# The odd heads of batches 2 and 3 shifted and summed by VectorE in every pass of the loop

## What was changed

In every pass with attention, the odd heads of the second pair of batches (2 and 3) now take the form that `last` had. ScalarE takes the even heads of batch 2, copies the first latent, takes the even heads of batch 3, and then one exponential of 512 columns in place. VectorE shifts those scores in step 2, behind the maxima, and sums their rows in step 4, ahead of both inverses. The waits on the semaphores of shift and sum count one per pass.

```diff
@@ -553,19 +553,21 @@
                 if groups[-1] == 2 * BLK - 1:
                     last.then_inc(exp_done, 1)
 
-            def exp_even(u, half):
-
-                act.wait_ge(max_ready, TB * u + 2 * half + 1)
-                for b in (2 * half, 2 * half + 1):
+            def exp_even(u, half, batches=(0, 1)):
+
+                if batches[0] == 0:
+                    act.wait_ge(max_ready, TB * u + 2 * half + 1)
+                for b in [2 * half + b for b in batches]:
                     for g in range(0, 2 * BLK, 2):
                         cols = slice(g * S, (g + 1) * S)
                         at = b % 2 * TILE + g // 2 * S
                         last = act.activation(prob[:, b, cols], s_bank[2 * half][:, at:at + S], ACT.Exp,
                                               bias=rowmax[:, b, g:g + 1], accum_out=rowsum[:, b, g:g + 1])
-                last.then_inc(exp_done, 1)
-
-            def exp_shifted(half):
-                act.wait_ge(sc_shifted, half + 1)
+                if batches[-1] == 1:
+                    last.then_inc(exp_done, 1)
+
+            def exp_shifted(u, half, last=False):
+                act.wait_ge(sc_shifted, u + 1 + (half if last else 0))
                 act.activation(odd_probs(half), odd_probs(half), ACT.Exp).then_inc(exp_done, 1)
 
             def copy_prob_t(u, b, free=False):
@@ -652,11 +654,10 @@
                 u, v = t - 1, t - 2
                 for n in range(UNITS):
                     if n == 4 and attention:
-                        exp(u, 2, range(BLK))
+                        exp_even(u, 1, (0,))
                         copy_latent(t, 0)
-                        exp(u, 2, range(BLK, 2 * BLK))
-                    if n == 5 and attention:
-                        exp(u, 3)
+                        exp_even(u, 1, (1,))
+                        exp_shifted(u, 1)
                     if 5 <= n <= 6 and attention:
                         copy_prob_t(u, n - 5)
                     if n == 11 and more:
@@ -721,13 +722,13 @@
                 tanh(v, 0)
                 high_hidden(v, 0)
                 exp_even(u, 0)
-                exp_shifted(0)
+                exp_shifted(u, 0, last=True)
                 tanh(v, 1)
                 exp_even(u, 1)
                 copy_prob_t(u, 0)
                 high_hidden(v, 1)
                 tanh(v, 2)
-                exp_shifted(1)
+                exp_shifted(u, 1, last=True)
                 tanh(v, 3)
                 copy_prob_t(u, 1)
                 high_hidden(v, 2)
@@ -853,11 +854,11 @@
                 dve.tensor_tensor(odd_probs(half), s_bank[2 * half + 1][:].rearrange("p (b i l) -> p b i l", b=2, l=S),
                                   top, ALU.add).then_inc(sc_shifted, 1)
 
-            def sums(u, half):
+            def sums(u, half, last=False):
                 dve.wait_ge(exp_done, TB * u + 2 * half + 2)
                 dve.tensor_reduce(rowsum[:, 2 * half:2 * half + 2, 1::2], odd_probs(half), AX_X,
                                   ALU.add).then_inc(sum_done, 1)
-                dve.wait_ge(sum_done, half + 1)
+                dve.wait_ge(sum_done, u + 1 + (half if last else 0))
 
             def inverses(u, b):
                 dve.wait_ge(exp_done, TB * u + b + 1)
@@ -967,13 +968,15 @@
                     if 1 <= n <= 2 and attention:
                         maxima(u, 2 * n - 2)
                         maxima(u, 2 * n - 1)
+                    if n == 2 and attention:
+                        shift(u, 1)
                     if 2 <= n <= 3 and attention:
                         inverses(u, n - 2)
                     if n == 3 and ending:
                         gate(v, 2)
                     if n == 4 and attention:
+                        sums(u, 1)
                         inverses(u, 2)
-                    if n == 5 and attention:
                         inverses(u, 3)
                     if 4 <= n <= 6 and ending:
                         gate(v, n - 1)
@@ -1018,13 +1021,13 @@
                 shift(u, 0)
                 maxima(u, 2)
                 maxima(u, 3)
-                sums(u, 0)
+                sums(u, 0, last=True)
                 inverses(u, 0)
                 inverses(u, 1)
                 shift(u, 1)
                 gate(v, 1)
                 gate(v, 2)
-                sums(u, 1)
+                sums(u, 1, last=True)
                 inverses(u, 2)
                 inverses(u, 3)
                 gate(v, 3)
```

## The program it belongs to

```python
scores = jnp.einsum('bhsr,bhlr->bhsl', q_r, k_r)
attn = jax.nn.softmax(scores, axis=-1)
ctx_c = jnp.einsum('bhsl,bld->bhsd', attn, kv_r)
...
x = x + attention(layernorm(x), ctx_512)
x = x + ffn(layernorm(x))        # silu(gate) * up, then down
```

## Baseline

| what | before |
|---|---|
| median of 3 runs | 429.11 us (428.99 to 433.49) |
| the profiled execution | 432.06 us |
| its span | 430.3 us |
| TensorE matmul (PE) busy | 397.2 us, 92% |
| TensorE weight load (PEld) busy | 350.6 us, 81% |
| VectorE (DVE) busy | 297.1 us, 69% |
| GpSimd (POOL) busy | 223.1 us, 52% |
| ScalarE (ACT) busy | 206.2 us, 48% |
| granted TensorE clock, mean | 0.98 of full speed |

### Profiler output for the unedited kernel

How to read it: one execution, slowest core, us unless ns; L and a number is a source line. 1 busy time by engine, 2 the same in 40 slices (tenths; PEclk the granted TensorE clock), 3 DMA queues, 4 the chain that set the end, 5 groups by cost and what they waited for, 6 DMA issues and landing times.

```text
span 430.3 us, 12285 instructions
## 1 busy us (share of the span) xinstructions
PE 397.2 (92%) x4549; PEld 350.6 (81%) x4549; DVE 297.1 (69%) x661; ACT 206.2 (48%) x781; POOL 223.1 (52%) x224
## 2 busy tenths in 40 slices
PE   7879959899999999999999999999999999997885
PEld 6868648787888989799888988898979988976684
DVE  3517965568667867687776876777768686666654
ACT  2346835532495039613664249413952366418614
POOL 1217854644484447635673358444763568343324
PEclk9997999899999999999999999999999999998799
DMA  7992212102200022101300031002200121011000
GB/s 278 364 281 75 75 28 62 49 26 56 58 27 26 26 67 58 27 16 39 85 25 24 24 85 49 24 24 70 57 26 18 43 59 29 22 37 39 2 26 28
DMA packets 34111, 26.21 MB, mean 61 GB/s; under 512 B 12064, under 2 KB 33440, under 8 KB 34080
## 3 DMA queue, kind: packets, MB, share of 16 engines
q1 hardware_dynamic: 27936, 20.47, 16.6%
q10 hardware_dynamic: 6144, 5.32, 4.2%
HBM read 15.28 MB, written 2.10 MB: 40 GB/s over the span
## 4 chain that ended last, share of the span: by engine, by line
PE 46%; ACT 14%; DVE 13%; issue 10%; POOL 7%; SPq 4%; DMA 4%; POOLq 0%; ACTq 0%; DVEq 0%
PE banks L1129 15%; ACT prob L551 10%; PE banks L1219 9%; PE banks L1152 7%; PE banks L1245 4%; SPq L384 4%; PE banks L1210 3%; PE banks L1260 3%; POOL q_long L447 3%; DVE qsin L817 3%; DMA q_short<-q_mixed 2%; PE banks L1197 2%; DVE tanh_g L904 2%; DVE tanh_g L907 2%; ACT tanh_g L593 2%
## 5 line engine op out<-in xcount | busy, mean ns | idle before, releaser
L1129 PE MATMUL banks<-xt,a_w 128*128 128x256 f32 x1152 | 161.0, 289 | 3.6 <-DVE a_w L926 1.9
L1129 PEld LDWEIGHTS banks<-xt,a_w 128*128 128x128 f32 x1152 | 144.9, 191 | 9.8 <-issue 4.4
L447 POOL TENSOR_TENSOR q_long<-q_long,qsin 128x512 f32<-128x512 f32 x64 | 83.1, 1298 | 99.1 <-DVE qsin L817 99.1
L551 ACT ACTIVATE prob<-banks,rowmax 128x64 f32<-128x64 f32 x224 | 68.8, 394 | 8.1 <-DVE rowmax L845 8.1
L534 ACT ACTIVATE latent<-banks 128x512 f32<-128x512 f32 (+1 forms) x39 | 20.2, 535 | 98.0 <-PE banks L1152 97.9
L817 DVE TENSOR_TENSOR qsin<-banks,ropeq 128x512 f32<-128x512 f32 x96 | 65.3, 680 | 0.0
L447 POOL TENSOR_TENSOR q_mixed<-q_mixed,qsin 128x512 f32<-128x512 f32 x32 | 41.0, 1281 | 44.1 <-DVE qsin L817 43.9
L551 ACT ACTIVATION_READ_ACCUMULATOR prob<-banks,rowmax 128x1 f32 x224 | 59.7, 289 | 0.0
L816 DVE TENSOR_TENSOR q_long<-banks,ropeq 128x512 f32<-128x512 f32 x64 | 43.9, 685 | 21.3 <-PE banks L1129 20.4
L1245 PE MATMUL banks<-x2t,gu_w 128*128 128x256 f32 x352 | 52.2, 292 | 3.4 <-DVE x2t L896 2.0
L1245 PEld LDWEIGHTS banks<-x2t,gu_w 128*128 128x128 f32 x352 | 45.1, 191 | 10.7 <-issue 5.0
(11 more groups left out here) (94 smaller groups left out, 533.7 us busy)
## 6 DMA issues: line engine op xcount, KB each, us to landing
q_short<-q_mixed SPq DMA_DIRECT2D x256, 32.0 KB, 1.9
xn<-in_x SPq DMA_DIRECT2D x8, 256.0 KB, 2.8
wq_in<-in_wq SPq DMA_DIRECT2D x8, 256.0 KB, 6.9
wq_in<-in_wo_t ACTq DMA_DIRECT2D x4, 512.0 KB, 6.5
xres<-in_x SPq DMA_DIRECT2D x8, 256.0 KB, 2.8
out_y<-y SPq DMA_DIRECT2D x16, 128.0 KB, 1.7
wkcq_in<-in_w_kc_q SPq DMA_DIRECT2D x8, 192.0 KB, 7.9
gu_in<-in_gate_up_t ACTq DMA_DIRECT2D x2, 704.0 KB, 8.6
```

The source lines that it names most:

```text
L447: pool.tensor_tensor(q, q, qsin[:, n % 2, :], ALU.add).then_inc(q_summed, 1)
L551: last = act.activation(prob[:, b, cols], s_bank[2 * (b // 2) + g % 2][:, at:at + S], ACT.Exp, bias=rowmax[:, b, g:g + 1], accum_out=rowsu ...
L1129: mm = pe.matmul(q_ps[n % 2][:, half * TILE:(half + 1) * TILE], a_w[:, ws, k, g, kind, half, :], xt[:, xs, k, :], start=(i == 0), stop=(i ...
```

## Expected

TensorE was taken to bound the loop; 0.75 us of ScalarE's lead, less what the shift eats, gave 0.6 us per pass, 3.6 us over six, so 425.5 us, 8 times in 10 between 422.8 and 428.9 us.

## On the chip

New time over old: 0.9903, so faster.

Timed beside the kernel before, 20 runs of each on the same chip: 427.44 us median (425.28 to 429.68) against 431.81 us (428.99 to 433.52). The ratio is 0.9903, 95% interval 0.9881 to 0.9925, so the change takes about 4.2 us, a little under 1%.

The account below looks back on a forecast made before the run.

Parts of the forecast that it names:

- The cause: Full passes: TensorE's wait for gate 4, 5.5 us in six, comes from its tanh standing behind ScalarE's exponentials.
- The time: Whole kernel: 3.6 us less over six passes, giving 425.5 us.
- What a pass gives: Each full pass: 0.6 us less, with the other 0.3 us of TensorE's wait for gate 4 staying.
- ScalarE's lead: ScalarE behind its exponentials: about 1.7 us earlier per pass, of which about 0.75 us reaches gate 4.
- That deduction: TensorE ahead of its wait for gate 4: the shift delays rope and latent sum, which eats into the gap.
- ScalarE's saving: ScalarE's exponentials in each pass: eight left out save 2.3 us, the long one costs 0.65 us, about 1.7 us earlier.
- VectorE's side: VectorE in each pass: shift 0.67 us, sum 0.68 us; the sum makes gate 3 and the next rope 0.6 us later each.
- The shift and the latent sum: VectorE's shift pushes a rope back some 0.3 us, and TensorE's latent sum waits for that rope.
- The way to the other side: VectorE, held at the sum, hands ropes over late; TensorE stalls, some 0.7 us per pass beyond the gain; about 433 us.
- The first pass and the final stage: First pass with attention and final stage, outside the six full passes: both keep their time.

Follow-up runs that it names:

- VectorE's half alone: Kernel before with all 32 exponentials, plus a shift and a sum of 512 columns per pass on VectorE that nobody reads; 432.05 us, ratio 0.9984.

## Afterwards

### Why the prediction was right

**The cause.** The kernel is faster because the 5.5 us in six waits of TensorE for gate 4 of the feed-forward, one in each full pass ahead of the turn (transposition) of batch 2's probabilities, shrank to 1.5 us; the six full passes together are 3.97 us shorter (275.53 to 271.56 us), out of 4.4 us between the spans. Gate 4 is a step of VectorE that waits for a tanh of ScalarE, and it had been late because that tanh stood behind ScalarE's exponentials: with eight exponentials of odd heads left out of each full pass, and nothing given to VectorE, the wait vanished and a pass fell from 46.49 to 45.38 us. With VectorE's half alone a pass stayed at 46.50 us.

**The time.** Forecast were 425.5 us from 429.11 us, 3.6 us less; measured were 427.44 against 431.81 us in 20 runs each, ratio 0.9903 (0.9881 to 0.9925), about 4.2 us less. The way and the size hold. The forecast time is 1.9 us too low because it started from the median of three runs of the kernel before, and 20 runs put that kernel 2.7 us higher.

**What a pass gives.** The forecast was 0.6 us per pass with some 0.3 us of wait left. The pass lost 0.65 us (46.49 to 45.84 us), and 0.25 us of wait stayed. The 0.6 us came partly by luck, as two errors that offset each other: 0.75 us of ScalarE's lead were to reach gate 4, a figure without a working, and 0.64 us did; and some 0.15 us were taken off (0.75 to 0.6 us) because the shift delays TensorE ahead of the gap. That deduction was not due. As long as TensorE still waits for gate 4, a small delay ahead of the gap shortens the wait and not the gain: gate 4 came 0.64 us earlier and the pass fell by 0.65 us.

**ScalarE's saving.** The exponentials of 64 columns start 0.29 us apart, so eight take 2.3 us; that step holds. The long one was counted with the 0.65 us for which it is recorded, but the next instruction starts 0.52 us behind it (215.12 to 215.64 us), so ScalarE got slightly more than was counted, 1.8 us. The Trainium skill, "ScalarE: Activation LUTs", section "What ACT_TABLE_LOAD costs", states 186 ns plus 0.833 ns per column for an activation with immediate scale and bias, and that neighbours overlap by about 93 ns. An estimate from these figures is 0.52 us for 512 columns, and the traces agree: 0.52 us in the changed kernel and 0.53 us where a second such exponential was added.

**VectorE's side.** The sum was expected to push gate 3 and the next rope (VectorE's first step on a query unit) 0.6 us back, and 0.75 us of ScalarE's lead to reach gate 4. Counted from the pass's first block of scores, gate 3 began 0.87 us later (12.23 to 13.10 us), the rope 0.83 us later (13.08 to 13.91 us), and the last step of gate 4 began 0.64 us earlier (16.20 to 15.56 us). Both delays were sized a little too small and the lead a little too large. Tanh 4 itself began only 0.66 us earlier (15.01 to 14.35 us): a copy ahead of it in ScalarE's order waited 0.79 us for TensorE, which the forecast had left out. It ended 0.30 us ahead of gate 4 all the same. What holds gate 4 now is not tanh 4 but this chain: long exponential, sum, inverses, gate 3, rope. Two runs show it. With the long exponential moved ahead of batch 3's even heads the remaining wait vanished and a pass took 45.57 us; with a second exponential of 0.53 us set ahead of it, the pass grew by 0.53 us to 46.37 us and the kernel took 432.08 us, against 432.32 us for the kernel before in the same rounds.

**The shift and the latent sum.** The rope behind the shift was forecast 0.3 us later, and with it TensorE's latent sum, which reads what such ropes make. The rope came 0.16 us later and the latent sum 0.10 us later (7.86 to 7.96 us from the first scores); at TensorE's last matmuls ahead of the gap 0.04 us of it was left (15.09 to 15.13 us). This term was sized too large. With the shift and the sum added to the kernel before, the latent sum came as late as that (7.96 us) and a pass still took 46.50 us: ahead of a wait of 0.9 us the delay costs nothing.

**The way to the other side.** The forecast named 433 us if VectorE, held at the sum, handed its ropes over too late. In the changed kernel VectorE did stand at the sum for 1.24 us and the next rope came 0.83 us later, but no wait of TensorE for query units came in with every pass: its longest one, 0.8 us, occurs once, as in the kernel before. Waits of TensorE in the changed kernel, 68 to 404 us:

```profile
PE banks L1155 <- POOL q_long L447: 0.8, 1, 0.8
PE banks L1155 <- DVE qsin L818: 0.2, 1, 0.2
```

With the shift and the sum added to the kernel before, and none of the exponentials taken away, a pass stayed at 46.50 us and the ratio at 0.9984 (0.9945 to 1.0023). VectorE had 0.95 us of idle time ahead of gate 4, which took the added work in. In the changed kernel that idle time is gone, and the sum stands in the chain to gate 4.

**The first pass and the final stage.** They were forecast to keep their time. Behind the last full pass 42.29 and 42.14 us were left. The first pass with attention was 1.59 us longer in the profile (45.07 to 46.66 us, first scores to first scores), and what lies ahead of it 1.87 us shorter. This does not come from the change: the changed kernel with one more exponential has the same first pass apart from that one, and took 44.30 us for it. What differs is a wait for the flag of the weights and the clock behind it, told below.

### What to carry to other kernels

An engine at 48% busy made the fullest one wait 0.9 us in every pass, through one gate that stood behind its longest queue; look for the wait that comes back on the fullest engine, follow it to the queue that makes it, and take that wait as the size of what can be gained (here 5.5 us in six passes, of which 4.0 came). A delay that falls ahead of such a wait is not to be taken off the gain. When work moves from one engine to another, count the new wait that joins the two: on the old schedule the moved work was free in VectorE's idle time (46.50 against 46.49 us for a pass), and what kept the last 0.25 us of a pass was that VectorE's sum had to wait for the last exponential of the queue, with gate, rope and gate lined up behind it. The order within ScalarE's queue then counts too: the same exponentials, with the long one earlier, took the last 0.26 us off a pass.

### What the runs showed of the hardware

Recorded lengths on ScalarE are not what an instruction costs in a queue. Two of the first exponentials of a pass of the kernel before:

```profile
209.21 0.31 ACT L551 ACTIVATE prob<-banks,rowmax 128x64 f32<-128x64 f32 x1
...
209.49 0.31 ACT L551 ACTIVATE prob<-banks,rowmax 128x64 f32<-128x64 f32 x1
```

Up to the last one of the pass, at 219.37 us, the recorded length grows from 0.31 to 0.52 us, while neighbours start some 0.29 us apart at either end; the long one is recorded with 0.79 us in a pass of the loop, 0.65 us in the final stage of the kernel before, and the next instruction starts 0.52 us behind it. Starts should be counted, not lengths.

The profiled executions are uneven ahead of the full passes, and the granted clock shows it. Windows of the kernel after (stretch; length; busy time of each engine and instructions; granted clock; share and rate of DMA):

```profile
70.00:80.00 10.00, 6.89 (x53) 5.35 (x52) 4.38 (x10) 5.68 (x38) 5.55 (x5) 0.74 0.18 53
```

and of the changed kernel with one more exponential of 512 columns:

```profile
70.00:80.00 10.00, 7.76 (x90) 7.00 (x83) 5.20 (x11) 7.92 (x47) 5.87 (x5) 1.00 0.20 56
```

In the first, TensorE was idle for 3.1 us in this stretch, waiting for the flag of the weights, and behind that the clock was at 1.2 GHz for a while, as this window of the kernel after shows:

```profile
76.00:78.00 2.00, 2.00 (x24) 1.09 (x16) 0.55 (x1) 0.00 (x0) 2.00 (x3) 0.50 0.06 16
```

In the second the same wait was 2.2 us and the clock stayed at 2.4 GHz. The length of the wait does not decide it alone: the kernel before with a shift and a sum added on VectorE also waited 2.2 us, and its clock had a mean of 0.83 from 70 to 80 us. The first pass with attention took 46.66 us in the one and 44.30 us in the other (110.66 - 66.36), although the second has more to do. The clock has the largest part in this: the 40 matmuls behind the wait took 6.13 us in the one (75.62 to 81.75 us) and 3.35 us in the other (75.52 to 78.87 us), of which the other gave some back in a wait of 1.1 us for probabilities. Ahead of the first full pass, two single executions can thus differ by a third of this change or more (112.20 against 110.66 us). What decides whether the clock falls there was not tested.

The end of the executions is uneven too. From the end of GpSimd's last addition to the end of the span there are 2.2 us in the kernels before and after and in the kernel before with a shift and a sum added on VectorE. There are 3.9 to 4.2 us in the other three: with exponentials left out, with the long one moved ahead, with one more added. Only the last store runs in this time; the cause stays open. So spans of single executions don't tell these kernels apart; their passes do.
